# A vision tower in one kernel: weights and identity loaded first, expert-weight pieces dealt as 6, 8 and 22, and the last four half copies issued on ScalarE's queue

## The chip, the cores and the metric

The kernel runs on one core of one Trainium2 chip. The metric is the device time of one execution in microseconds (us), median over runs. A core has TensorE (PE), VectorE (DVE), ScalarE (ACT), GpSimd (POOL) and SyncE (SP), each with its own instruction queue, executed in order, and 16 DMA engines that they share. Engines wait for one another by semaphores.

## The reference

64 images of 96x96x3 are cut into 36 patches of 768 numbers. Everything is float32.

```
z = layernorm(patches) @ W_proj + b_proj           # 64 x 36 x 256
h = concat(cls, layernorm(z)) + pos_emb            # 64 x 37 x 256
x = layernorm(h)
q = up(x @ Wd_q) + rope(...)                       # latent attention, 16 heads of 16
k = up(x @ Wd_kv) + rope(x @ Wk_r)
v = (x @ Wd_kv) @ Wu_v
h = h + softmax(q k' / scale) v @ Wo + bias
x = layernorm(h)
h = h + sum over the 2 best of 8 experts:          # FFN 256 -> 1024 -> 256
    weight * layernorm(x + (gelu(x Wi) * sigmoid(x Wg)) Wo) * gamma + beta
```

## The kernel before

Three images (111 token rows) make a group, there are 22 groups, and in the token phase two groups make a pair (PAIRS = 11). The stages follow each other:

- **Start.** w_proj (768x256) is loaded in two halves, three blocks of 128 rows on SyncE's queue (line 386) and three on ScalarE's (746). ScalarE scales its six blocks by the first layernorm's gain (753), TensorE makes a bias row of it (1364) and column sums (1369), and VectorE subtracts a share of the sums (998). `w_ready` then releases the first token product and SyncE's loads of expert weights.
- **Token phase** (`tokens_in` and `phase1`). For each pair s: TensorE multiplies the patch columns with the weights (1380, 24 matmul records), ScalarE squares the patch rows for their variance (740), VectorE normalizes twice and adds the embeddings, ScalarE normalizes again, and TensorE turns the result (1390). Patch rows and columns are loaded three pairs ahead on ScalarE's queue. Product s waits until VectorE has read product s-2, and VectorE's step s waits for ScalarE's squares of s-1.
- **Turn stage.** In six chunks c (one image of each group's three, half the groups) TensorE makes the latents' products (1419, 1424), ScalarE copies the latents (`latents`, 764 and 766), TensorE goes on from them (1431, 1434), VectorE applies the rotation for keys (half m = 2c) and queries (m = 2c+1) (`rope_half`, 1024 to 1034), GpSimd adds and so "turns" each half (590, 592), and SyncE copies it into `keys` or `queries` in four DMAs (`move_turned`, 437). There are four `turned` buffers, and two of `rot`, so VectorE's half m waits for the turning of m-2, and GpSimd's half m for the copies of m-4. From half 1 on the copies also wait for the end of the token phase's buffers (`x1T_ready`).
- **Attention** (`phase3`). A software pipeline over the 22 groups: `lay_queries`, scores, maximum and subtraction, exponential, sums, transposes, values, projection, layernorm, logits. `turned_in(eng, half)` waits for the copies; VectorE calls `turned_in(v, 1)` at s = 2, before it touches group 1, since later buffers lie over the turned ones.
- **Routing and experts.** 44 slots of 128 tokens run through their expert's weights. These stages are not touched.

The expert weights are needed as a rounded high part and a rest. Six experts' weights are split beside the other stages, in 36 pieces of 512 KB. SyncE loads piece q (`load_part`, 398) into one of four `raw_part` buffers; ScalarE rounds it (`round_part`, 699) into one of three `hi_part` buffers; GpSimd subtracts (`lower_part`, 577); SyncE stores both (`store_part`, 404 and 406). The load of piece q waits for the low store of q-4, the rounding of q for the high store of q-3. In the kernel before 9 pieces are dealt in the token phase (one in each step from s = 2), 6 in the turn stage (9 at half 0, then 10 to 14 at halves 2, 3, 4, 6 and 7) and 21 in attention, one per group. After its pieces SyncE asks for the first expert's weights (`first_weights_0`, 472), which ScalarE rounds after the last group (837).

The order of each engine's work is written out by hand; what stands behind a waiting instruction on the same engine waits too.

## Time and profile before

| | us |
|---|---|
| median of 3 runs | 817.96 (817.57 to 817.99) |
| profiled execution | 823.2, span 821.4 |
| TensorE busy | 748.7, 91% of the span |
| VectorE busy | 564.2 |
| ScalarE busy | 454.6 |
| GpSimd busy | 403.9 |
| first token product starts | 19.31 |
| token phase ends on TensorE | 94.5 |
| VectorE starts group 1 of attention | 180.19 |

The profiled execution carries the profiler, so its time stands a little above the median. All times of the trace are counted from its first instruction. In a timeline a line is start, duration, engine, line of the kernel, operation, output and input, count, and in brackets the idle time before it and what ended it. PE MATMUL records are pipelined, and a float32 matmul leaves two of them. SPq and ACTq are the issuing of DMAs.

### The profile page before, as it was taken

How to read it: one execution, taken by the hardware profiler on the slowest of the kernel's cores; microseconds unless marked ns; L12 is line 12 of the kernel's file. 1: busy time of each engine (PE TensorE's matmuls, PEld its weight loads, DVE VectorE, ACT ScalarE, POOL GpSimd, SP SyncE). 2: the span in 40 equal slices, each digit the busy share in tenths (PEclk: the TensorE clock that was granted, in tenths of full speed). 3: DMA queues.
4: the chain of work that ended last, by engine and by line, in shares of the span. 5: the costliest groups of instructions: out<-in, count | busy, mean ns of one | idle time of the engine just before them, and what ended most of it. 6: DMA issues, size and time to landing. Idle time of an engine off the chain costs nothing.

```text
span 821.4 us, 17099 instructions
## 1 busy us (share of the span) xinstructions
PE 748.7 (91%) x4304; PEld 625.1 (76%) x4305; DVE 564.2 (69%) x1566; ACT 454.6 (55%) x934; POOL 403.9 (49%) x440
## 2 busy tenths in 40 slices
PE   4998789879999999899999999997999999999981
PEld 3776545469898888468888888886888888888871
DVE  1685796447788887887676766774667677667762
ACT  1454733337687775455566655564555566656540
POOL 5132346567667663013445545552555455555533
PEclk9998989978999999989999999999999999999995
DMA  9999925877787777555859317547211124741111
GB/s 305 304 357 382 328 97 169 287 247 287 240 261 251 258 230 260 176 198 226 322 161 360 72 28 251 179 146 265 45 26 27 26 33 171 274 139 28 27 22 13
DMA packets 51069, 153.55 MB, mean 187 GB/s; under 512 B 9700, under 2 KB 25188, under 8 KB 44596
## 3 DMA queue, kind: packets, MB, share of 16 engines
q1 hardware_dynamic: 39156, 125.54, 42.5%
q0 software_dynamic: 8448, 11.72, 8.1%
q10 hardware_dynamic: 3392, 15.47, 5.4%
q8 instruction: 27, 0.44, 0.2%
q14 instruction: 46, 0.38, 0.1%
HBM read 98.99 MB, written 48.71 MB: 180 GB/s over the span
## 4 chain that ended last, share of the span: by engine, by line
PE 67%; DMA 12%; DVE 11%; issue 4%; SPq 3%; ACT 2%; POOL 1%; ACTq 0%; DVEq 0%; POOLq 0%
PE banks L1598 9%; PE banks L1600 8%; PE banks L1599 8%; PE banks L1616 5%; PE banks L1617 5%; PE banks L1618 5%; PE banks L1607 4%; DMA weight_lo<-raw_part 4%; PE banks L1463 3%; PE banks L1492 3%; PE banks L1502 3%; DMA raw_part<-expert_weights 3%; DMA up_sb<-weight_hi 2%; PE banks L1380 2%; DMA up_sb<-expert_rows 2%
## 5 line engine op out<-in xcount | busy, mean ns | idle before, releaser
L889 ACT ACTIVATE hid<-banks 128x512 f32<-128x512 f32 x88 | 52.6, 598 | 171.2 <-PE banks L1600 171.1
L1598 PE MATMUL banks<-up_sb,xsT_hi 128*128 x352 | 142.2, 404 | 5.7 <-issue 3.4
L1600 PE MATMUL banks<-up_sb,xsT_lo 128*128 x352 | 137.7, 391 | 0.0
L1599 PE MATMUL banks<-up_sb,xsT_hi 128*128 x352 | 137.6, 391 | 0.0
L577 POOL TENSOR_TENSOR raw_part<-raw_part,hi_part 128x512 fp32r<-128x512 f32 x72 | 90.0, 1270 | 71.0 <-DVE resid L965 37.0
L1276 DVE SCALAR_TENSOR_TENSOR hid<-gate_sb,hid 128x512 f32<-128x512 f32 x88 | 75.3, 855 | 68.9 <-ACT gate_sb L890 67.5
L1616 PE MATMUL banks<-down_sb,hidT_hi 128*128 x352 | 104.2, 296 | 2.7 <-ACT banks L884 2.6
L1617 PE MATMUL banks<-down_sb,hidT_hi 128*128 x352 | 100.5, 286 | 0.0
L1618 PE MATMUL banks<-down_sb,hidT_lo 128*128 x352 | 100.5, 285 | 0.0
L667 POOL TENSOR_TENSOR y_norm<-y_norm,down_sb 128x256 f32<-128x256 f32 x44 | 32.9, 748 | 117.0 <-DVE y_norm L1320 117.0
L675 POOL DMA_INDIRECT out<-y_out,x_token x44 | 70.4, 1599 | 36.7 <-POOL y_out L672 33.9
L1598 PEld LDWEIGHTS banks<-up_sb,xsT_hi 128*128 128x128 f32 x352 | 66.3, 188 | 18.3 <-issue 7.3
L1600 PEld LDWEIGHTS banks<-up_sb,xsT_lo 128*128 128x128 f32 x352 | 66.1, 188 | 14.3
L1599 PEld LDWEIGHTS banks<-up_sb,xsT_hi 128*128 128x128 f32 x352 | 66.4, 189 | 10.7
L1380 PE MATMUL banks<-w_scaled,xT 128*111 128x257 f32 x264 | 62.3, 394 | 11.1 <-DVE z_sb L970 9.9
L1616 PEld LDWEIGHTS banks<-down_sb,hidT_hi 128*128 128x128 f32 x352 | 68.4, 194 | 3.3 <-issue 3.1
L1617 PEld LDWEIGHTS banks<-down_sb,hidT_hi 128*128 128x128 f32 x352 | 68.4, 194 | 0.0
L1618 PEld LDWEIGHTS banks<-down_sb,hidT_lo 128*128 128x128 f32 x352 | 68.2, 194 | 0.0
L1380 PEld LDWEIGHTS banks<-w_scaled,xT 128*111 128x111 f32 x264 | 47.3, 182 | 24.3 <-issue 13.0
L1281 DVE SCALAR_TENSOR_TENSOR hidT_lo<-banks,hidT_hi 128x512 fp32r<-128x512 f32 x88 | 60.0, 682 | 1.7 <-ACT hidT_hi L895 1.6
L654 POOL DMA_INDIRECT xs<-x_rows,x_token x40 | 43.4, 1085 | 30.7 <-POOL x_token L652 26.9
L877 ACT ACTIVATE banks<-up_sb 128x512 f32 x88 | 55.4, 629 | 4.5 <-issue 4.5
(219 smaller groups left out, 1711.1 us busy)
## 6 DMA issues: line engine op xcount, KB each, us to landing
raw_part<-expert_weights SPq DMA_DIRECT2D x36, 512.0 KB, 6.1
weight_hi<-hi_part SPq DMA_DIRECT2D x36, 512.0 KB, 5.1
weight_lo<-raw_part SPq DMA_DIRECT2D x36, 512.0 KB, 4.1
up_sb<-weight_hi SPq DMA_DIRECT2D x12, 1024.0 KB, 7.2
up_sb<-weight_lo SPq DMA_DIRECT2D x12, 1024.0 KB, 10.1
up_sb<-expert_rows SPq DMA_DIRECT2D x8, 1024.0 KB, 14.2
x_in<-patch_rows ACTq DMA_DIRECT2D x11, 672.0 KB, 10.3
xT<-patch_cols ACTq DMA_DIRECT2D x11, 666.0 KB, 9.2
```

The lines of the kernel that those rows point to most:

```text
L577: ins = pool.tensor_tensor(part.bitcast(f32r), part, hi_part[:, q % HI_BUFFERS, i * 512:(i + 1) * 512].bitcast(f32), ALU.subtract)
L675: pool.indirect_dma_start(out=out, out_offset=bass.IndirectOffsetOnAxis(ap=x_token[:, buf, :], axis=0), in_=y_out[:, par, :], in_offset=No ...
L877: A(bank[2 * c][:, :], up_sb[:, ds(at + U_BIAS_UP, 512)].bitcast(f32), ACT.Copy)
L1276: v.scalar_tensor_tensor(hid[:, c, :], gate_sb[:, c, :], 1.0, hid[:, c, :], ALU.add, ALU.mult).then_inc(S["hid_ready"], 1)
L1281: v.scalar_tensor_tensor(hidT[1][:, par, 4 * c:4 * c + 4, :], bank[4 + c][:, :].rearrange("p (k n) -> p k n", k=4), 0.5, hidT[0][:, par, 4 ...
L1380: ins = mm(bank[2 * par + i][0:ROWS, 0:ZCOLS], xT[:, s % X_AHEAD, i, k, :], w_scaled[:, k, :], start=(k == 0), stop=(k == 5))
L1598: mm(dst, xsT[0][:, par, k, :], up_weight(e, t, 0, at, 512), start=False, stop=True, skip_group_check=True)
L1599: mm(dst, xsT[0][:, par, k, :], up_weight(e, t, 1, at, 512), start=False, stop=True, skip_group_check=True)
L1600: ins = mm(dst, xsT[1][:, par, k, :], up_weight(e, t, 0, at, 512), start=False, stop=True, skip_group_check=True)
L1616: mm(y_bank, hidT[0][:, par, k, :], down_weight(e, 0, k * DIM, DIM), start=False, stop=True, skip_group_check=True)
L1617: mm(y_bank, hidT[0][:, par, k, :], down_weight(e, 1, k * DIM, DIM), start=False, stop=True, skip_group_check=True)
L1618: ins = mm(y_bank, hidT[1][:, par, k, :], down_weight(e, 0, k * DIM, DIM), start=False, stop=True, skip_group_check=True)
```

## The change

- SyncE loads its half of w_proj before colb, then waits for both halves before it loads the identity (128 of the constants' columns) and two row tiles. The other constants are loaded after the token phase. ScalarE loads patch rows 0 behind the scaling.
- ScalarE signals each scaled block, and TensorE sums them one by one, after 14 products of ones with ones. The bias product and the two row sums on VectorE move behind the first pair.
- Pieces: 0 to 5 in the token phase; 6 and 7 (`TAIL_PARTS`), rounded by ScalarE around its first step after the latents of c = 0 and lowered by GpSimd before it turns anything; 8 to 13 at halves 0, 1, 2, 3, 5 and 6; 22 from piece 14 on in attention.
- SyncE copies halves 0 to 7. ScalarE copies 8 and 9 after the last latents, 10 after `lay_queries(0)`, 11 after `lay_queries(1)`, each with four DMAs, ahead of attention.
- The two memsets of `probs` and `v_blocks` are done behind half 10 rather than behind all. Waits for the last turned half stand at ScalarE's pT copies and at VectorE's step 2 in their place.

```diff
--- before.py
+++ after.py
@@ -51,9 +51,10 @@
 PART_BEGIN = 2
-PARTS_TOKENS = PAIRS - PART_BEGIN
-TURN_PARTS = {0: 9, 2: 10, 3: 11, 4: 12, 6: 13, 7: 14}
-PARTS_BEFORE = 15
+PARTS_TOKENS = 6
+TURN_PARTS = {0: 8, 1: 9, 2: 10, 3: 11, 5: 12, 6: 13}
+TAIL_PARTS = (6, 7)
+PARTS_BEFORE = 14
 X_AHEAD = 3
...
@@ -256,7 +257,7 @@
         S = {n: sem(n) for n in (
-            "const_loaded colb_loaded wproj_loaded rows_loaded tiles_loaded weights_loaded part_hi part_lo "
+            "const_loaded ident_loaded colb_loaded wproj_loaded wproj_more rows_loaded tiles_loaded weights_loaded part_hi part_lo "
             "zeroed mv_set ones_set "
...
@@ -382,11 +383,13 @@
         def _(sp):
+            sp.dma_start(wproj_sb[:, 0:3, :], w_proj[0:384, :].rearrange("(k p) n -> p k n", p=128)).then_inc(S["wproj_loaded"], 16)
             sp.dma_start(colb[:, :], cols_pack).then_inc(S["colb_loaded"], 16)
-            sp.dma_start(wproj_sb[:, 0:3, :], w_proj[0:384, :].rearrange("(k p) n -> p k n", p=128)).then_inc(S["wproj_loaded"], 16)
+            sp.wait_ge(S["wproj_loaded"], 16)
+            sp.wait_ge(S["wproj_more"], 16)
+            sp.dma_start(ident, consts[:, 0:128]).then_inc(S["ident_loaded"], 16)
             sp.dma_start(rowb[:, :], rows_pack[0:2 * DIM].partition_broadcast(128)).then_inc(S["rows_loaded"], 16)
             sp.dma_start(tiles_sb[:, :, :], row_tiles).then_inc(S["tiles_loaded"], 16)
-            sp.dma_start(const[:, :], consts).then_inc(S["const_loaded"], 16)
 
...
@@ -437,13 +440,16 @@
             sp.wait_ge(S["keys_zeroed"], 1)
-            for m in range(2 * CHUNKS):
+            sp.dma_start(const[:, 128:], consts[:, 128:]).then_inc(S["const_loaded"], 16)
+            for q in TAIL_PARTS:
+                parts(q)
+            for m in range(2 * CHUNKS - 4):
                 if m == 1:
+                    parts(TURN_PARTS[0])
+                    parts(TURN_PARTS[1])
                     sp.wait_ge(S["x1T_ready"], PAIRS)
-                if m == 0:
-                    parts(TURN_PARTS[m])
                 move_turned(m)
-                if m > 0 and m in TURN_PARTS:
+                if m > 1 and m in TURN_PARTS:
                     parts(TURN_PARTS[m])
...
@@ -596,6 +602,11 @@
 
+                    if m == 2 * CHUNKS - 2:
+                        need_first(pool, "turned_c", 2 * m + 2)
+                        need_first(pool, "rope_ps", 8 * (CHUNKS - 1) + 2)
+                        pool.memset(probs[:, :, HEADS * TOKENS:], 0.0).then_inc(S["attn_zero"], 1)
+                        pool.memset(v_blocks[:, :, :, HEADS:, :], 0.0).then_inc(S["attn_zero"], 1)
                     if m in (2 * PER_GROUP + 2, 2 * PER_GROUP + 3):
...
@@ -606,13 +617,11 @@
 
+            for q in TAIL_PARTS:
+                lower_part(q)
             for c in range(CHUNKS):
...
 
-            pool.wait_ge(S["turned_c"], 4 * CHUNKS)
-            pool.wait_ge(S["rope_ps"], 8 * CHUNKS)
-            pool.memset(probs[:, :, HEADS * TOKENS:], 0.0).then_inc(S["attn_zero"], 1)
-            pool.memset(v_blocks[:, :, :, HEADS:, :], 0.0).then_inc(S["attn_zero"], 1)
             pool.wait_ge(S["bias_ready"], 1)
...
@@ -743,15 +752,17 @@
 
-            act.dma_start(wproj_sb[:, 3:6, :], w_proj[384:768, :].rearrange("(k p) n -> p k n", p=128)).then_inc(S["wproj_loaded"], 16)
+            act.dma_start(wproj_sb[:, 3:6, :], w_proj[384:768, :].rearrange("(k p) n -> p k n", p=128)).then_inc(S["wproj_more"], 16)
             load_cols(0)
-            load_rows(0)
             act.wait_ge(S["colb_loaded"], 16)
             A(table_end[0:1, 0:1], colb[0:1, 0:1], ACT.Sqrt, scale=0.0)
-            act.wait_ge(S["wproj_loaded"], 32)
-            for k in range(6):
-                ins = A(w_scaled[:, k, 0:DIM], wproj_sb[:, k, :], ACT.Copy, scale=colb[:, 10 + k:11 + k])
-            ins.then_inc(S["w_scaled_c"], 1)
+            act.wait_ge(S["wproj_more"], 16)
+            for k in (3, 4, 5):
+                A(w_scaled[:, k, 0:DIM], wproj_sb[:, k, :], ACT.Copy, scale=colb[:, 10 + k:11 + k]).then_inc(S["w_scaled_c"], 1)
+            act.wait_ge(S["wproj_loaded"], 16)
+            for k in (0, 1, 2):
+                A(w_scaled[:, k, 0:DIM], wproj_sb[:, k, :], ACT.Copy, scale=colb[:, 10 + k:11 + k]).then_inc(S["w_scaled_c"], 1)
+            load_rows(0)
             load_cols(1)
...
@@ -768,6 +779,19 @@
                 phase1(s)
+            def move_turned(m):
+                c, q = divmod(m, 2)
+                half, image = divmod(c, PER_GROUP)
+                here = slice(half * CHUNK, half * CHUNK + CHUNK)
+                need(act, "turned_c", 2 * m + 2)
+                for hp in range(2):
+                    for h in range(2):
+                        at = image * PAIR_ROWS + 2 * hp + h
+                        rows = slice(at, at + PAIR_ROWS - 3, 4)
+                        to = queries[rows, :, here] if q else keys[rows, :, hp, here]
+                        act.dma_start(to, turned[hp * 64:hp * 64 + 64, m % TURNED, h, :]).then_inc(S[f"moved{m % TURNED}"], 16)
+
             def lay_queries(g):
...
@@ -779,15 +803,25 @@
                 latents(c)
+                if c == 0:
+                    round_part(TAIL_PARTS[0])
                 if c < 3:
                     phase1(PAIRS + 1 + c)
+                if c == 0:
+                    round_part(TAIL_PARTS[1])
                 if c == 3:
...
                         round_part(TURN_PARTS[m])
+                if c == CHUNKS - 1:
+                    move_turned(2 * c - 2)
+                    move_turned(2 * c - 1)
             lay_queries(0)
+            move_turned(2 * CHUNKS - 2)
             lay_queries(1)
+            move_turned(2 * CHUNKS - 1)
+            act.wait_ge(S["const_loaded"], 16)
 
...
@@ -800,6 +834,7 @@
                     need(act, "pv_ps", g - 1)
+                    need(act, "turned_c", 4 * CHUNKS)
                     need(act, "pT_ps", 2 * g + 1)
...
@@ -992,17 +1027,18 @@
             v.wait_ge(S["ones_set"], 2)
-            v.wait_ge(S["w_scaled_c"], 1)
+            v.wait_ge(S["w_scaled_c"], 6)
             v.wait_ge(S["sums_ps"], 1)
...
                                        w_scaled[:, k:k + 3, 0:DIM], ALU.mult, ALU.add).then_inc(S["w_ready"], 1)
-            v.wait_ge(S["tiles_loaded"], 16)
-            v.wait_ge(S["rows_loaded"], 16)
-            v.tensor_tensor(add_rows[:, :], tiles_sb[0:ROWS, 1, :], tiles_sb[0:ROWS, 2, :], ALU.add).then_inc(S["rows_ready"], 1)
-            v.wait_ge(S["c_ps"], 1)
-            v.tensor_tensor(c_row[:, :], bank[7][0:ROWS, 0:DIM], b_proj[:, :], ALU.add).then_inc(S["rows_ready"], 1)
-            v.wait_ge(S["rows_ready"], 2)
+            def rows_of_sums():
+                v.wait_ge(S["tiles_loaded"], 16)
+                v.wait_ge(S["rows_loaded"], 16)
+                v.tensor_tensor(add_rows[:, :], tiles_sb[0:ROWS, 1, :], tiles_sb[0:ROWS, 2, :], ALU.add).then_inc(S["rows_ready"], 1)
+                v.wait_ge(S["c_ps"], 1)
+                v.tensor_tensor(c_row[:, :], bank[7][0:ROWS, 0:DIM], b_proj[:, :], ALU.add).then_inc(S["rows_ready"], 1)
+                v.wait_ge(S["rows_ready"], 2)
 
...
@@ -1035,6 +1071,8 @@
                 phase1(s)
+                if s == 0:
+                    rows_of_sums()
                 if s == 5:
...
@@ -1046,6 +1084,7 @@
 
+            v.wait_ge(S["const_loaded"], 16)
             third = cst(C_THIRD, ROWS)
...
@@ -1131,7 +1170,7 @@
                     turned_in(v, 1)
-                    v.wait_ge(S["attn_zero"], 4)
+                    v.wait_ge(S["turned_c"], 4 * CHUNKS)
                 phase3(s)
...
@@ -1358,16 +1397,20 @@
             mm, tr = pe.matmul, pe.transpose
-            pe.wait_ge(S["wproj_loaded"], 32)
-            pe.wait_ge(S["colb_loaded"], 16)
-            for k in range(6):
-                ins = mm(bank[7][0:ROWS, 0:DIM], colb[:, 16 + k:17 + k].broadcast_to([128, ROWS]), wproj_sb[:, k, :], start=(k == 0), stop=(k == 5))
-            ins.then_inc(S["c_ps"], 1)
+            pe.wait_ge(S["ones_set"], 1)
+            for _ in range(14):
+                mm(bank[5][:, 0:128], ones_sb[:, :], ones_sb[:, :], start=True, stop=True)
             pe.wait_ge(S["ones_set"], 2)
-            pe.wait_ge(S["w_scaled_c"], 1)
-            for k in range(6):
-                ins = mm(bank[6][:, 0:DIM], ones_sb[:, :], w_scaled[:, k, 0:DIM], start=(k == 0), stop=(k == 5))
+            for i, k in enumerate((3, 4, 5, 0, 1, 2)):
+                pe.wait_ge(S["w_scaled_c"], i + 1)
+                ins = mm(bank[6][:, 0:DIM], ones_sb[:, :], w_scaled[:, k, 0:DIM], start=(i == 0), stop=(i == 5))
             ins.then_inc(S["sums_ps"], 1)
+            def rows_of_bias():
+                pe.wait_ge(S["colb_loaded"], 16)
+                for k in range(6):
+                    ins = mm(bank[7][0:ROWS, 0:DIM], colb[:, 16 + k:17 + k].broadcast_to([128, ROWS]), wproj_sb[:, k, :], start=(k == 0), stop=(k == 5))
+                ins.then_inc(S["c_ps"], 1)
 
...
@@ -1400,9 +1443,11 @@
                 tokens_in(s)
+                if s == 0:
+                    rows_of_bias()
                 if s == 3:
                     bias_and_router()
-                    pe.wait_ge(S["const_loaded"], 16)
+                    pe.wait_ge(S["ident_loaded"], 16)
                 turn_tokens(s - 4)
...
@@ -1441,6 +1486,7 @@
 
+            pe.wait_ge(S["const_loaded"], 16)
             pe.wait_ge(S["rope_c"], 12 * CHUNKS - 8)
...
```

## Rows read from the trace of the kernel before

**Rows 1.** ScalarE's, TensorE's and VectorE's timeline of the start: start us, us, engine line op
```profile
9.77 0.51 ACT L753 ACTIVATE w_scaled<-wproj_sb,colb 128x256 f32<-128x256 f32 x1 [5.94 <-DMA wproj_sb<-w_proj]
...
9.79 5.46 PE L1364 MATMUL banks<-wproj_sb,colb 128*111 128x256 f32 x12 [9.79 <-DMA wproj_sb<-w_proj]
...
15.04 3.01 PE L1369 MATMUL banks<-w_scaled,ones_sb 128*128 128x256 f32 x12
...
18.20 1.82 DVE L998 SCALAR_TENSOR_TENSOR w_scaled<-banks,w_scaled 128x768 f32<-128x768 f32 x2 [17.09 <-PE banks L1369]
```

**Rows 2.** DMA issues of the whole run: tile, queue, count, KB each, us to landing
```profile
up_sb<-expert_weights SPq DMA_DIRECT2D x4, 1024.0 KB, 6.2
...
wproj_sb<-w_proj ACTq DMA_DIRECT2D x1, 384.0 KB, 3.5
```

**Rows 3.** TensorE's timeline from 0 to 200 us
```profile
19.31 16.07 PE L1380 MATMUL banks<-w_scaled,xT 128*111 128x257 f32 x72 [1.25 <-DVE w_scaled L998]
...
79.73 5.38 PE L1380 MATMUL banks<-w_scaled,xT 128*111 128x257 f32 x24
...
89.09 5.44 PE L1380 MATMUL banks<-w_scaled,xT 128*111 128x257 f32 x24 [3.60 <-DVE z_sb L970]
...
151.08 2.12 PE L1431 MATMUL banks<-latT,wk_sb 128*128 128x407 f32 x4 [3.70 <-ACT latT L766]
153.00 4.14 PE L1434 MATMUL banks<-ctq,wq_sb 128*128 128x407 f32 x8
...
163.82 2.90 PE L1434 MATMUL banks<-ctq,wq_sb 128*128 128x407 f32 x8
```

**Rows 4.** windows: stretch, length, engines' busy us, granted clock, DMA share, GB/s
```profile
2.00:4.00 2.00, 0.00 (x0) 0.00 (x0) 0.00 (x0) 1.49 (x2) 2.00 (x1) 1.00 0.79 251
4.00:6.00 2.00, 0.00 (x0) 0.00 (x0) 0.00 (x0) 0.00 (x0) 2.00 (x1) 1.00 1.07 416
...
10.00:12.00 2.00, 2.00 (x5) 1.48 (x6) 0.00 (x0) 2.00 (x6) 2.00 (x1) 1.00 1.04 379
...
20.00:22.00 2.00, 2.00 (x11) 1.59 (x10) 1.56 (x8) 0.21 (x1) 0.00 (x0) 1.00 0.60 165
...
50.00:55.00 5.00, 4.38 (x23) 3.44 (x22) 3.86 (x16) 2.69 (x7) 0.36 (x1) 1.00 1.02 401
```

**Rows 5.** the chain that ended last, token phase: start us, us, what
```profile
68.13 12.77 DMA raw_part<-expert_weights
```

**Rows 6.** ScalarE's timeline from 0 to 200 us
```profile
71.54 1.06 ACT L699 ACTIVATE hi_part<-raw_part 128x1024 fp32r<-128x1024 f32 x1 [3.50 <-DMA raw_part<-expert_weights]
...
80.98 1.06 ACT L699 ACTIVATE hi_part<-raw_part 128x1024 fp32r<-128x1024 f32 x1 [4.52 <-DMA raw_part<-expert_weights]
...
148.99 1.06 ACT L699 ACTIVATE hi_part<-raw_part 128x1024 fp32r<-128x1024 f32 x1 [5.92 <-DMA raw_part<-expert_weights]
...
170.11 0.70 ACT L812 ACTIVATE probs<-work 111x592 f32<-111x592 f32 x1 [5.83 <-POOL work L615]
```

**Rows 7.** SyncE's timeline, first and last group of half copies after 120 us
```profile
128.82 2.58 SPq L437 DMA_DIRECT2D queries<-turned  x4
...
174.10 2.58 SPq L437 DMA_DIRECT2D queries<-turned  x4
```

**Rows 8.** GpSimd's timeline, a piece lowered and the last half turned
```profile
111.63 2.50 POOL L577 TENSOR_TENSOR raw_part<-raw_part,hi_part 128x512 fp32r<-128x512 f32 x2 [4.42 <-ACT hi_part L699]
...
168.69 0.90 POOL L592 TENSOR_TENSOR turned<-rot 128x407 f32<-128x407 f32 x1
```

**Rows 9.** the chain that ended last, end of the turn stage
```profile
176.07 3.83 DMA queries<-turned
```

**Rows 10.** VectorE's timeline, the start of group 1
```profile
180.19 0.78 DVE L1092 TENSOR_REDUCE top<-banks 111x16 f32<-111x592 f32 x1 [8.29 <-DMA queries<-turned]
```

**Rows 11.** timeline of the end of attention, SyncE and ScalarE
```profile
320.27 0.37 SPq L472 DMA_DIRECT2D up_sb<-expert_weights  x1
...
334.39 3.70 ACT L837 ACTIVATE up_sb<-up_sb 128x2048 fp32r<-128x2048 f32 x2
```

## The prediction, made before the change ran

> **What bounds the kernel now.** I read the page first (its 40 slices say that the first 200 us are the uneven part; TensorE and the DMA engines take turns at being full), then the chain of waits, then the timelines of TensorE, ScalarE, SyncE and GpSimd up to 200 us. The change leaves the routing and the expert slots alone, so all but its last point lies there. Four things hold that part up.
>
> First the start. Scaling w_proj begins at 9.77, when the half that SyncE issues behind colb is in (ScalarE's half took 3.5 to land). The bias product (line 1364) takes 5.46 us, the column sums (1369) 3.01, the centring 1.1, and the first token product starts at 19.31 [rows 1 to 3].
>
> Second, the token phase is bound by transfers. From 50 to 55 us, as in every such stretch from 22 to 85, the DMA share is at 1; only from 20 to 22 it dips to 0.60 [rows 4]. The chain goes through 12.77 us of one piece's load [rows 5]. ScalarE waits for loaded pieces with the rest of its step behind them: piece 5 is rounded at 71.54, piece 6 at 80.98 after 4.52 of waiting [rows 6]. So token product 9 starts at 79.73, but product 10 only at 89.09, after 3.60 of idling [rows 3]. An undisturbed product takes 5.44, a step about 5.9.
>
> Third, the turn stage (keys and queries). ScalarE waits 5.92 for piece 14 and rounds it at 148.99, with the latents queued behind; TensorE idles 3.70 and then runs two groups at the lower pace [rows 3, 6].
>
> Fourth, SyncE's queue. From 128.82 to 176.7 it issues nearly without a pause: eleven half copies (2.6 to 3.6 us each) and five pieces (about 3 each). GpSimd ends the last half at 169.6, its copies are issued from 174.10 to 176.7 and land at 179.9, and VectorE starts group 1 at 180.19 after 8.29 of waiting [rows 7 to 10]. From there the attention groups run at TensorE's own pace of 6.2 to 6.6.
>
> **The start.** Now the SyncE half of w_proj goes first, colb second; the bulk of the constants (676.5 KB less 64 KB of identity) and patch rows 0 come later. Both halves of w_proj and the first patch columns are 1.47 MB. At 251 GB/s from 2 to 4 us and 416 from 4 to 6 [rows 4] they are through at 6.3; colb lies behind the SyncE half, and nothing is scaled without it. So scaling starts at 6.4 (bounds 4.3, ScalarE's half alone, and 9.8) and its six instructions, 0.42 apart, end at 8.9. The column sums follow block by block, 0.5 a block at the pace of line 1369. Fourteen products of 128 columns stand ahead of them from 1.1 us on: 3.5 us at that pace, 6.4 at the pace of line 1364. I take 7.5 for their end, 10.5 for the sums, 11.7 for the first token product: 7.6 earlier, bounds 5 and 10. The bias product moves behind token product 0, where it costs TensorE twelve records of 0.25, 3.0; so product 1 ends 4.6 earlier, not 7.6.
>
> What makes line 1364 slower (0.455 a record) than 1369 (0.25) the granted clock does not show: it reads 1.00 (the 2.4 GHz level) from 10 to 12 us, in the slow products, as from 20 to 22 in the fast ones [rows 1, 4]. The Trainium skill, "TensorE: Matmul & The Clock Gate", section "What's actually happening", says that the array starts at the lower of its rates and that activity releases it; by it the fourteen products do what they are for. Were it not so, six blocks would take 5.5 instead of 3.0, and 2.5 us of the start would be lost.
>
> **The token phase.** These 4.6 us are not carried over, because the DMA engines are full. What counts is when piece 5 is in. The bytes ahead of it are the same but for 0.63 MB of constants, 1.8 us at 350 GB/s; and the dip at 20 to 22 us (0.4 of 2 us, 0.8) closes, since the first pieces are released with the earlier weights. So piece 5 is rounded 2.6 earlier, bounds 0 and 7.6. Pieces 6 and 7 are no longer rounded in this phase. Without piece 6 token product 10 follows product 9: 79.73 + 5.44 + 0.3 = 85.5 instead of 89.09, 3.6 gained, 1.5 at the least if a patch transfer takes its place. Together 6.2.
>
> **The turn stage.** Pieces 6 to 9 now stand in c=0, 10 and 11 in c=1, 12 in c=2, 13 in c=3; GpSimd lowers each in 2.50 [rows 8]. Shifted by the 6.2, VectorE wants its third half at 110.2 (it began it at 116.4) and for it the first half must be turned; GpSimd lowers piece 6 at 97, piece 7 when ScalarE has rounded it behind its step, from 105.4 to 107.9, and turns the half by 109.7. The second is due at 114.2 and turned, behind piece 8, at 114.0. So the lowerings just fit, and by the sixth half GpSimd has caught up. I count 0, bounds 0 and 3. Piece 11 is loaded once piece 8's low half is stored behind the first half's copies: issued at 113.7, there at 119, and the latents behind its rounding are wanted at 122: 0. Piece 14 leaves the stage: TensorE's 3.70 go, and 4.14 less 2.90 and about 0.6 of slow running [rows 3]: 5.5, bounds 0 and 5.5.
>
> SyncE keeps eight halves and four pieces, 33 us of issuing, and is done before the last half is turned. The last half's copies go out on ScalarE when GpSimd is done: 2.6 to issue and 3.83 to land, 6.4 instead of the 10.6 between 169.6 and 180.19, so 4.2. But ScalarE now issues four halves (10.3 us), and behind the last stand the rounding of piece 14 (1.06) and the exponential of group 0, which used to come at 170.11, far ahead of the landing; now it is 1 to 2 us behind the last issue, and the first probabilities, their transposes and the pT copies ahead of group 1's exponential follow it. I count 2.0 against the change, bounds 0 and 6. The two memsets that this exponential waited for move ahead of it, at no cost. The new waits of VectorE (const_loaded, the last turned half) end before its wait for the copies.
>
> The Trainium skill, "DMA: Bandwidth & Descriptors", section "Issuing engines are not separate DMA queues", says that a second issuing engine saves only the sequencer's time to initiate. The landing of 3.83 bears on it [rows 9]; by the rule it stays, and a reader who expects it to shrink would count up to 3.8 more.
>
> **The end of attention.** It now holds 22 pieces. The first expert's weights are asked for at 320.27, behind the stores of the last piece; one more piece, a group later, moves that by up to 6. ScalarE rounds them at 334.39, some 8 us after they can have landed (such loads took 6.2 in the median), so most is covered: I count 0.7, bounds 0 and 4 [rows 2, 11]. GpSimd's extra 2.5 and ScalarE's 1.06 fall beside groups at TensorE's pace.
>
> **Sum.** 6.2 + 5.5 + 4.2 - 2.0 - 0.7 = 13.2. The profiled execution took 823.2 around its span of 821.4, so it would take 810.0; the median of the runs is 5.2 below it: 804.8.
>
> **Rivals.** *Only the turn stage gains.* The patch tiles are asked for earlier and take their turn ahead of the pieces, so piece 5 is no earlier, and another transfer fills the place of piece 6. For it speaks the full DMA share. Then 7.0 plus 0 to 1.5: 810.
>
> *The transfers bind less than I think.* The start's 4.6 are kept whole and 3.6 come on top, 8.2, or 802.8; where piece 5's own wait of 3.50 goes too [rows 6], 799.3. Against it the same share speaks.
>
> *The new deal starves the turn stage (slower).* Before, two of its six roundings waited for their loads, and the one of 5.92 cost TensorE 5.5. Now pieces 9 to 12 are rounded directly ahead of latents, with loads issued behind copies and GpSimd's lowerings, and only 3 us to spare for piece 11. Each that comes as late as piece 14 did costs 5.5. One gives 810.3, two 815.8, and from the third on (821.3) the kernel is slower; all four give 827.
>
> *It does not do what it says.* The last copies wait for ScalarE as they did for SyncE (2.0 becomes 6), the start drowns in the full transfers (6.2 becomes 1.5), and the end costs its 4: 817 to 818.
>
> **Numbers.** Forecast 0.58, only the turn stage 0.17, transfers that bind less 0.12, starved turn stage 0.08, no effect 0.05. What can be told from no change is 0.2%, 1.6 us. From the cases: faster 0.89, within 0.04, slower 0.07. The range 798 to 812 takes in the first three and the starved stage with one stall.
>
> **What would show it.** The first product of line 1380 near 11.7; the sixth piece rounded near 69; the last token product from 83 to 88; TensorE's six c steps without an idle of 3 us ahead of line 1431; the last half's copies on ScalarE's queue within 1 us of GpSimd's last sum, and VectorE's second group near 164 to 167. The prediction is wrong if the last token product ends after 92, if line 1431 or 1434 waits for latents, or if ScalarE waits for the first expert's weights after attention.

## The result, and the profile after

The changed kernel is slower: 828.57 us in the median of 4 runs (825.55 to 831.90), beside 817.77 for the kernel before in the same runs (814.09 to 817.99). The ratio is 1.0135, with a 95% interval of 1.0100 to 1.0171. Forecast were 804.8 and a range of 798 to 812. The profiled execution took 831.9 with a span of 830.1, 8.7 more than the one of before; its granted clock is 0.950, before's 0.958. The line numbers of the changed kernel are 3 to 46 higher than before's: the token product is line 1423 (1380), rounding 708 (699), `move_turned` 440 on SyncE (437) and 793 on ScalarE, the scores 1509 (1463), the exponential 847 (812), the x2 store 464 (458).

The start did what it should, and the token phase threw it away. TensorE's timeline after; these lines answer [rows 1, 3]:

```profile
1.12 6.12 PE L1402 MATMUL banks<-ones_sb 128*128 128x128 f32 x28 [1.12 <-DVE w_scaled L967]
7.08 2.76 PE L1406 MATMUL banks<-w_scaled,ones_sb 128*128 128x256 f32 x12
11.08 5.44 PE L1423 MATMUL banks<-w_scaled,xT 128*111 128x257 f32 x24 [1.25 <-DVE w_scaled L1033]
...
40.58 7.13 PE L1423 MATMUL banks<-w_scaled,xT 128*111 128x257 f32 x24
51.02 7.12 PE L1423 MATMUL banks<-w_scaled,xT 128*111 128x257 f32 x24 [2.93 <-DVE z_sb L1005]
...
82.04 5.44 PE L1423 MATMUL banks<-w_scaled,xT 128*111 128x257 f32 x24 [0.47 <-DVE z_sb L1005]
87.78 5.44 PE L1423 MATMUL banks<-w_scaled,xT 128*111 128x257 f32 x24
...
157.50 2.90 PE L1479 MATMUL banks<-ctq,wq_sb 128*128 128x407 f32 x8
166.42 3.24 PE L1509 MATMUL banks<-keys,work 96*111 96x74 f32 x16 [6.03 <-ACT work L801]
```

The first token product starts at 11.08 (before 19.31), but the last ends at 93.2 (before 94.5). Three of the products between (from 40.58, 51.02 and 74.06) take 7.12 instead of 5.44, behind idle times; the granted clock is 0.50, the level of 1.2 GHz, from 42 to 44 us and from 52 to 54. What they wait for stands in SyncE's and ScalarE's timelines:

```profile
13.21 0.47 SPq L401 DMA_DIRECT2D raw_part<-expert_weights  x1
...
14.19 5.61 SPq L421 DMA_DIRECT2D wq_sb<-wq  x1
19.85 2.71 SPq L422 DMA_DIRECT2D wk_sb<-wk  x1
22.60 8.39 SPq L423 DMA_DIRECT2D router_row<-rows_pack  x1
...
33.65 8.05 SPq L401 DMA_DIRECT2D raw_part<-expert_weights  x1
```

```profile
43.33 1.06 ACT L708 ACTIVATE hi_part<-raw_part 128x1024 fp32r<-128x1024 f32 x1 [10.25 <-DMA raw_part<-expert_weights]
...
73.92 1.06 ACT L708 ACTIVATE hi_part<-raw_part 128x1024 fp32r<-128x1024 f32 x1 [3.05 <-DMA raw_part<-expert_weights]
```

From the sixth load on, five of SyncE's issue instructions take 2.6 to 8.4 us, where the same loads of before took 0.5 to 0.8. That they wait for the transfers ahead of them is my reading; the profile names no releaser. Piece 1, asked for at 13.21, is there at 43.33, 30 us later. Piece 5 is rounded at 73.92; before it was 71.54 [rows 6], and I had said 69. The last token product ends after 92, which was one of my signs of being wrong.

In the turn stage TensorE ends its last product at 160.4, 6.3 earlier than before, and the stall ahead of piece 14 (3.70) is no longer in the stage. Group 0's scores start at 166.42, at the same time as before. ScalarE, SyncE and GpSimd there, where [rows 7, 8] stood:

```profile
153.59 4.12 ACTq L793 DMA_DIRECT2D keys<-turned  x4
157.76 6.93 ACTq L793 DMA_DIRECT2D queries<-turned  x4
164.89 0.46 ACT L801 ACTIVATE work<-queries 32x296 f32<-32x296 f32 x1 [10.70 <-DMA keys<-turned]
...
173.77 2.58 ACTq L793 DMA_DIRECT2D queries<-turned  x4
...
177.44 0.68 ACT L847 ACTIVATE probs<-work 111x592 f32<-111x592 f32 x1
```

```profile
152.84 2.59 SPq L440 DMA_DIRECT2D keys<-turned  x4
...
160.23 6.46 SPq L440 DMA_DIRECT2D queries<-turned  x4
```

```profile
171.98 0.91 POOL L596 TENSOR_TENSOR turned<-rot 128x407 f32<-128x407 f32 x1 [7.99 <-DMA queries<-turned]
```

Laying group 0's queries (L801) stands behind two halves' issuing, and SyncE's own half 7 takes 6.46 for its four DMAs instead of 2.6 to 3.6. GpSimd waits for it 7.99 before the last half. The exponential of group 0 comes at 177.44, 7.3 later than before [rows 6]. VectorE starts group 1 at 179.23, hardly before the 180.19 of before and far from my 164 to 167, and group 2 at 188.00 (before 185.02). So the 6.3 us are gone by group 3 (192.25; before 191.77).

The last group's scores start at 317.70, 0.6 *earlier* than before (318.31). So all of the profiled difference, 8.7 us and 0.6 more, arises behind them. SyncE, VectorE and TensorE at the end, beside [rows 11]:

```profile
320.88 0.34 SPq L409 DMA_DIRECT2D weight_lo<-raw_part  x1
...
326.49 0.37 SPq L478 DMA_DIRECT2D up_sb<-expert_weights  x1
...
329.21 1.09 SPq L464 DMA_DIRECT2D x_rows<-x  x2
```

```profile
341.30 0.41 DVE L1119 TENSOR_SCALAR x<-resid,mv,rs_all 111x256 f32<-111x256 f32 x1 [5.16 <-DMA x_rows<-x]
```

```profile
346.98 0.90 PE L1590 MATMUL banks<-lg,const 111*111 111x168 f32 x2 [4.75 <-DVE lg L1213]
...
349.57 2.08 PE L1579 MATMUL banks<-up_sb,const 128*128 128x512 f32 x2
351.44 1.92 PE L1580 MATMUL banks<-up_sb,const 128*128 128x512 f32 x2
```

SyncE holds the order of its queue: the last piece's low store waits for GpSimd until 320.88, so the x2 stores (the normalized rows, x2 in the kernel) behind it are late, and the one of step 23 is issued at 329.21, right behind the first expert's 4.4 MB. It lands 11.5 us after its issue has ended, at 341.20, and VectorE needs its buffer for the last normalization. In the kernel before the same store stands behind the same weights and is no faster, but it is issued 6.2 us earlier. SyncE in before:

```profile
323.01 0.98 SPq L458 DMA_DIRECT2D x_rows<-x  x2
```

By the semaphore's updates in that trace it lands at 335.34, 11.8 us after its issue, and the normalization starts at 336.80 with no wait. The slack was 1.5 us, and the 22nd piece asks for 6.2. Behind the wait TensorE's products run at the lower clock: 1.92 instead of 1.02, granted clock 0.50 from 345 to 355 us. From the logits right behind the normalization (337.14 before, 341.64 after) to the first expert product it takes 33.3 us before and 37.1 after.

### The profile page after: what moved, and what is told of

Same layout as the page of the kernel before. It is cut to its first block, busy times and chain, and to the rows that moved or that the text cites. A ratio compares the mean times of both kernels' runs of the same rounds, so it can differ in the third digit from the quotient of the medians.

```text
span 830.1 us, 17161 instructions
## 1 busy us (share of the span) xinstructions
PE 755.2 (91%) x4332; PEld 630.8 (76%) x4333; DVE 565.7 (68%) x1566; ACT 454.3 (55%) x934; POOL 404.3 (49%) x440
## 4 chain that ended last, share of the span: by engine, by line
PE 63%; DMA 13%; DVE 10%; issue 5%; SPq 3%; ACT 2%; POOL 2%; ACTq 1%; DVEq 0%; POOLq 0%
PE banks L1644 9%; PE banks L1646 8%; PE banks L1645 8%; DMA raw_part<-expert_weights 5%; PE banks L1662 5%; PE banks L1663 5%; PE banks L1664 5%; PE banks L1653 4%; DMA up_sb<-expert_rows 4%; PE banks L1509 3%; PE banks L1548 2%; PE banks L1538 2%; DMA x_rows<-x 2%; DMA weight_lo<-raw_part 2%; PE banks L1557 1%
## 5 line engine op out<-in xcount | busy, mean ns | idle before, releaser
L1423 PE MATMUL banks<-w_scaled,xT 128*111 128x257 f32 x264 | 64.6, 405 | 9.6 <-DVE z_sb L1005 8.3
L708 ACT ACTIVATE hi_part<-raw_part 128x1024 fp32r<-128x1024 f32 x36 | 38.1, 1063 | 38.8 <-DMA raw_part<-expert_weights 33.9
L1653 PE MATMUL banks<-const,hid 128*128 128x128 f32 x352 | 53.2, 274 | 5.3 <-DVE hid L1315 5.3
## 6 DMA issues: line engine op xcount, KB each, us to landing
xT<-patch_cols ACTq DMA_DIRECT2D x11, 666.0 KB, 10.4
```

The lines of the kernel that those rows point to most:

```text
L1423: ins = mm(bank[2 * par + i][0:ROWS, 0:ZCOLS], xT[:, s % X_AHEAD, i, k, :], w_scaled[:, k, :], start=(k == 0), stop=(k == 5))
L1653: ins = tr(bank[4 + c][:, k * 128:(k + 1) * 128], hid[:, c, k * 128:(k + 1) * 128], ident)
```

## The experiments

The times are medians of 12 runs (6 of e10, e12 and e17, 7 of e11). The ratio to the kernel before in the same set decides; it comes from the single runs and is not the quotient of the medians. Before itself had medians of 814.76, 816.79, 818.31, 816.60 and 815.36 in the five sets. SyncE's order of the x2 store and the first expert's weights is called "store first" where the store leads.

| kernel | us | ratio to before | 95% |
|---|---|---|---|
| after + store first (e1) | 820.69 | 1.0042 | 1.0009 to 1.0076 |
| before + 22 pieces (e2) | 817.72 | 1.0027 | 0.9995 to 1.0059 |
| before + copies on ScalarE (e3) | 820.61 | 1.0068 | 1.0037 to 1.0100 |
| before + new start (e4) | 817.80 | 1.0039 | 1.0011 to 1.0067 |
| before again (e5) | 814.24 | 0.9995 | 0.9967 to 1.0022 |
| before + 22 + store first (e6) | 811.68 | 0.9938 | 0.9908 to 0.9969 |
| after + store first, SyncE copies (e7) | 813.47 | 0.9973 | 0.9941 to 1.0006 |
| e6 + new start (e8) | 814.97 | 0.9979 | 0.9948 to 1.0011 |
| e1 + queries laid first (e9) | 819.26 | 1.0016 | 0.9990 to 1.0043 |
| e8 + later release (e10) | 812.92 | 0.9918 | 0.9888 to 0.9948 |
| e6 + deal 6, 8, 22 (e11) | 811.75 | 0.9925 | 0.9893 to 0.9957 |
| e8 + late weights later (e12) | 811.00 | 0.9896 | 0.9863 to 0.9929 |
| e8 again (e13) | 812.45 | 0.9961 | 0.9929 to 0.9992 |
| e6 + late weights later (e14) | 811.07 | 0.9927 | 0.9899 to 0.9955 |
| e7 + late weights later (e15) | 809.08 | 0.9924 | 0.9896 to 0.9951 |
| e12 again (e16) | 812.76 | 0.9952 | 0.9920 to 0.9984 |
| after + products in the wait (e17) | 825.89 | 1.0115 | 1.0069 to 1.0160 |
| before + store first (e18) | 816.37 | 1.0008 | 0.9982 to 1.0035 |

Runs 1 to 4, 5 to 8, 9 to 12, 13 to 16 and 17 to 18 were sets, and the changed kernel itself ran before the first of them. An interval holds within its set. One and the same kernel stood at 0.9979 and 0.9961 in two sets (e8, e13) and at 0.9896 and 0.9952 in two others (e12, e16), so a difference between sets can be off by half a per cent.

**The parts alone.** e1 swaps two lines of the changed kernel in SyncE's `phase3`:

```diff
-                if s == GROUPS + 1:
-                    first_weights_0()
                 if live(s - NORM_LAG - 1) and s - NORM_LAG - 1 < GROUPS - X2_LATE:
                     store_x2(s - NORM_LAG - 1)
+                if s == GROUPS + 1:
+                    first_weights_0()
```

> The changed kernel, but at the step in which SyncE asks for the first expert's weights it first stores the normalized rows x2 of that step. Theory 1 (the small store stuck behind 4.4 MB of weights is what the end loses): the store lands near 331 to 333 instead of 341.2, VectorE's last normalization starts at 336 with no wait (it waited 5.16), and TensorE's counts behind it do not fall to the half clock; 8 us come back, about 820.5. Theory 2 (the 22nd piece simply holds SyncE six us longer and the weights themselves are late): the weights are asked for at least a store later, nothing comes back, 828 to 830. Theory 3 (only the wait goes, the clock stays low because TensorE idles anyway): 5 back, 823.5.

e2 changes the deal of the kernel before:

```diff
-TURN_PARTS = {0: 9, 2: 10, 3: 11, 4: 12, 6: 13, 7: 14}
-PARTS_BEFORE = 15
+TURN_PARTS = {0: 9, 2: 10, 3: 11, 4: 12, 6: 13}
+PARTS_BEFORE = 14
```

> The kernel before with one line changed: piece 14 leaves the turn stage, so that 22 pieces stand in attention. Theory 1 (the end pays for the 22nd piece): up to 5.5 won in the turn stage, 8.7 lost behind attention, so 820 to 824 and VectorE waits about 5 for the x2 store near 336. Theory 2 (the end's loss comes from something else in the change, such as the later queue of ScalarE): the turn stage's 5.5 stay, 812.5. Theory 3 (nothing of the turn stage's stall reaches the first groups): 826.

e3 takes the last copies alone (with the memsets and the two waits of the change):

```diff
-            for m in range(2 * CHUNKS):
+            for m in range(2 * CHUNKS - 4):
...
+                if c == CHUNKS - 1:
+                    move_turned(2 * c - 2)
+                    move_turned(2 * c - 1)
             lay_queries(0)
+            move_turned(2 * CHUNKS - 2)
             lay_queries(1)
+            move_turned(2 * CHUNKS - 1)
```

> The kernel before with only the last four half copies moved to ScalarE's queue, and the two memsets and waits that go with them. By the forecast's step (4.2 less 2.0) 2.2 are won, 815.6. Theory 1, from the trace of the changed kernel (group 0's queries and exponential come later by some 7 us, group 1's are no earlier): within 1 us of before, or up to 4 slower, 817 to 822.

e4 takes the start alone: first loads, scaling block by block, products of ones, the bias behind pair 0, the other constants behind the token phase.

> The kernel before with only the new start (weights and identity first, warm-up products, bias product behind pair 0, the other constants after the token phase), with nine pieces in the token phase. Theory 1 (the eight us are drowned because SyncE's loads pile up in full queues): first token product at 11.1, last token product's end within 2 us of before's 94.5, 816 to 818. By the forecast's step (piece 5 rounded 2.6 earlier) 815.2. Rival (the piece deal, not the queue, ate the start's gain): token phase ends 5 to 8 earlier, 810 to 813.

Theory 1 of e1 holds: in its trace the store is issued at 325.80, ahead of the weights, lands 1.5 us after its issue by the semaphore's updates, and the normalization starts at 335.61 with no wait. VectorE's line of e1, beside the one at 341.30 above:

```profile
335.61 0.41 DVE L1119 TENSOR_SCALAR x<-resid,mv,rs_all 111x256 f32<-111x256 f32 x1
```

The ratio falls by 0.93%, between two sets. e2's trace has the other half of the proof, the wait in the kernel before with one piece moved:

```profile
325.09 0.42 DVE L1080 TENSOR_SCALAR x<-resid,mv,rs_all 111x256 f32<-111x256 f32 x1 [4.88 <-DMA x_rows<-x]
```

From the start of the last group's scores to the end of the span the three traces with 22 pieces and the old order take 510.6 to 512.4 us (after, e2, e17), and the seventeen others 502.9 to 505.3. So this stretch is 5 to 9.5 us longer wherever the order is the old one and the pieces are 22, and nowhere else.

The other three parts are each a loss or level: the pieces 0.27% (interval to both sides of 0), the copies 0.68%, the start 0.39%. Their sum is 1.34%, and the whole change costs 1.35%; with 0.3% of uncertainty on each, that they meet so closely is luck. The copies' 0.68% are 5.5 us, a little over the 4 of Theory 1; my forecast's gain of 2.2 is excluded by the interval.

**Putting them together.**

> The kernel before, once more, to have its trace from the same chip as the others of this set. Expected within 0.2% of before, and by its trace an end of the token phase and of the turn stage as in the kernel with one line changed (88.3 and 152), if those differences from the trace of before (94.5 and 166.7) are the execution's and not the edit's; 94 and 160 or later if they are the edit's.

> The kernel before with piece 14 moved to attention (22 pieces there) and, in the step of the first expert's weights, the x2 store ahead of them. Theory 1 (the 22nd piece wins in the turn stage and its whole cost is the store stuck behind the weights): 5 or more below the kernel with the 22 pieces alone (which stood 0.27% above before), so 0.4 to 0.7% below before, 809 to 812. Rival (the end's cost is late weights, not the store): no better than the 22 pieces alone, 817.

> The changed kernel with the x2 store ahead of the first expert's weights and with all twelve halves copied by SyncE again. If the copies on ScalarE's queue are what is left of the loss (5.5 by the run that had them alone): 815, level with before. If SyncE's own backlog is as bad (the forecast's 4.2 less 2.0 was right in this surrounding): 823.

> The kernel before with the new start, 22 pieces in attention (nine still in the token phase, five in the turn stage) and the x2 store ahead of the weights; copies on SyncE. If the parts add: 3 above the kernel with 22 pieces and the store alone (the start cost 0.39% by itself), 813 to 815. If the start is worth what the forecast said (2.6 with nine pieces), 3 below it, 807 to 809.

e5 settles how a single trace may be read. Its profiled execution of the unchanged kernel took 810.6, not 823.2; the last token product ends at 89.0 instead of 94.5 and group 3's scores start at 180.3 instead of 191.8. From there to the end of the span it is 628.6 us, and 629.6 in the trace of before. So 5 us in the token phase and 6 more in the turn stage are what one execution may have beside another, and only the ratios size a part. The 6.3 us by which the changed kernel left the turn stage earlier are of that size too. The end of attention can lack its slack as well, since in e5 VectorE waits a moment for the same store:

```profile
322.29 0.41 DVE L1080 TENSOR_SCALAR x<-resid,mv,rs_all 111x256 f32<-111x256 f32 x1 [0.31 <-DMA x_rows<-x]
```

The pair e5 and e4 also shows the start: in e5 the token products run from 17.7 to 89.0, in e4 from 10.75 to 89.6; seven us earlier in, none earlier out.

e6 is 0.89% under e2 (between two sets), as Theory 1 says: the whole cost of the 22nd piece was the store. e7 agrees on the copies: 0.69% under e1, again between two sets. By e6 and e8, of one set, the start costs 0.41%. e7 and e8 differ in the deal of the pieces (6, 8 against 9, 5) and in where two memsets stand, and are level. The parts add within their intervals. SyncE and ScalarE in e7, where one queue copies everything:

```profile
153.45 3.54 SPq L440 DMA_DIRECT2D queries<-turned  x4
157.03 2.74 SPq L440 DMA_DIRECT2D keys<-turned  x4
159.82 2.58 SPq L440 DMA_DIRECT2D queries<-turned  x4
```

```profile
150.25 2.79 ACT L801 ACTIVATE work<-queries 32x296 f32<-32x296 f32 x6
...
159.87 0.70 ACT L842 ACTIVATE probs<-work 111x592 f32<-111x592 f32 x1 [5.75 <-DVE work L1129]
```

and the same places in e1, with two queues at it:

```profile
152.01 6.18 ACTq L793 DMA_DIRECT2D keys<-turned  x4
158.23 7.50 ACTq L793 DMA_DIRECT2D queries<-turned  x4
165.93 0.46 ACT L801 ACTIVATE work<-queries 32x296 f32<-32x296 f32 x1 [13.32 <-DMA queries<-turned]
```

```profile
155.27 9.46 SPq L440 DMA_DIRECT2D queries<-turned  x4
```

The queries are laid at 150.25 in e7 and at 165.93 in e1. A half takes 2.6 to 3.5 us to issue from SyncE alone (e7), and 6.2, 7.5 and 9.5 from the two queues at once (e1). All the same the two together are no slower. The work to compare is halves 7, 8 and 9 with one piece's two stores and one load. From one queue it takes 11.6 us in e7 (150.83 to 162.40), 12.0 in e6, 12.6 in e5 and 12.9 in before; from two queues 13.7 in e1 (152.01 to 165.73), 13.1 after, 12.1 in e3, 11.8 in e17 and 10.4 in e9. So the second queue brings nothing that can be told. But it takes its share from half 7, which is SyncE's and which GpSimd needs for its last half. The Trainium skill, "DMA: Bandwidth & Descriptors", section "Issuing engines are not separate DMA queues", says that a second engine saves only the time to initiate; here not even that is saved.

**Why the copies and the start lose.** e9 lets ScalarE lay group 0's queries ahead of copies 8 and 9; e10 lets SyncE ask for pieces and weights only when token product 0 is through; e11 gives e6 the deal 6, 8 and 22 with the old start; e12 moves five loads of e8 (wd, wq, wk, router's row, rope) behind the stores of piece 3.

```diff
--- e9, against e1
-                if c == CHUNKS - 1:
-                    move_turned(2 * c - 2)
-                    move_turned(2 * c - 1)
             lay_queries(0)
+            move_turned(2 * CHUNKS - 4)
+            move_turned(2 * CHUNKS - 3)
--- e10, against e8
             sp.wait_ge(S["w_ready"], 2)
+            sp.wait_ge(S["z_ps"], 1)
```

> The changed kernel with the x2 store ahead of the weights (0.42% above before by itself) and ScalarE laying group 0's queries before it issues copies 8 and 9, not behind them. Theory A (the copies cost because group 0's queries and exponential queue behind 15 us of issuing on ScalarE): lay_queries(0) near 150, and the 0.7% that the copies cost come back, 0.9960 to 0.9985 of before. Theory B (two queues issuing at once slow each other, so that half 7's copies and with them GpSimd's last half are 9 us later than with SyncE alone): group 1 is as late as it was, at most 2 us come back, 1.002 to 1.004.

> The new start with 22 pieces and the x2 store ahead of the weights, copies on SyncE, but SyncE asks for the expert pieces and the other weights only when token product 0 is through (near 16.2 instead of 11.3). Theory A (the start costs because the weights are asked for in the same microseconds as the patch tiles, and SyncE's issues then stall for 5 to 9 us each): no issue of SyncE before 30 us takes over 1, the token phase ends 3 earlier than in that kernel (90.6), and the time falls by 0.3 to 0.5%, to 0.994 of before or below. Theory B (the loss is from the constants moved behind the token phase or from the order of the first loads): no change, 0.998.

> Pieces dealt as 6, 8 and 22 with the old start, copies on SyncE, x2 store ahead of the weights. If the parts add (with the new start this deal and the one of 9, 5 and 22 were level, and the start cost 0.4%): 0.994 of before, level with the kernel that has 9, 5 and 22. If taking pieces 6 and 7 out of the token phase is worth the forecast's 3.6 where the start does not disturb it: 0.990.

> As the new start with 22 pieces and the x2 store ahead of the weights, but the five loads of late weights (wd, wq, wk, the router's row, rope; 0.95 MB in packets of 1 KB and less) are issued behind piece 3 instead of ahead of piece 2. Theory A (these loads in the first 30 us are what stalls SyncE's queue and delays pieces 1 and 2): piece 1 rounded near 32 instead of 39.7 and 0.3 to 0.5% less, 0.994 of before. Theory B (the same bytes cost the same wherever they stand): 0.998. A third possibility: the latents of chunk 0 wait for them, above 1.0.

e9 stands at 1.0016, and Theory A's 0.9960 to 0.9985 lies outside its interval. Whether anything came back is not shown: 0.26% lie between it and e1, of another set. SyncE's half 7 still takes 6.54 in its trace and GpSimd waits 7.37 for it. But the edit moved only the laying of the queries. The exponential of group 0 still stands behind the last half's copies:

```profile
166.65 2.58 ACTq L793 DMA_DIRECT2D queries<-turned  x4
...
170.32 0.68 ACT L846 ACTIVATE probs<-work 111x592 f32<-111x592 f32 x1
```

So e9 does not rule the order on ScalarE out, and e3, the run that had the copies alone, speaks for it. SyncE and ScalarE in e3:

```profile
157.47 3.59 SPq L437 DMA_DIRECT2D queries<-turned  x4
```

```profile
169.76 0.46 ACT L791 ACTIVATE work<-queries 32x296 f32<-32x296 f32 x1 [10.11 <-DMA queries<-turned]
...
177.36 0.68 ACT L832 ACTIVATE probs<-work 111x592 f32<-111x592 f32 x1
```

Half 7 takes 3.59 there, GpSimd does not wait for it and ends its last half at 168.7 (before 169.6), and yet 0.68% are lost. VectorE starts group 1 at 179.41, about as before (180.19), but group 2 only at 187.92 (before 185.02), since group 0's exponential is 7.3 late. In e3 what comes late is ScalarE's own work behind its issues; after, in e1 and in e9 GpSimd's wait for half 7 comes on top. How the 5.5 us divide between the two stays open.

e10's time fell, but not in the way Theory A said; SyncE's lines of e10:

```profile
18.80 4.26 SPq L421 DMA_DIRECT2D wq_sb<-wq  x1
...
26.19 7.36 SPq L423 DMA_DIRECT2D router_row<-rows_pack  x1
```

The stalls are nearly as long (2.3 to 7.4), the token phase ends at 91.2 (90.6 in e8). In e12's trace they are gone (no issue before 60 us takes over 1), piece 1 is rounded at 37.98 (39.72 in e8), and the ratio was the lowest of all. But e8 had run in another set, so the next four are one set.

> The new start, 22 pieces, the x2 store ahead of the weights and the copies on SyncE, once more, beside the next three. Expected as it stood in its own set, 0.998 of before (815); below 0.994 if the difference to the kernels with later weights came from the sets and not from the edit.

> The kernel before with 22 pieces and the x2 store ahead of the weights (0.9938 by itself), with the five late loads behind piece 3. Theory A (the late loads only hurt where the new start throws them among the patch tiles): 0.993 to 0.994, no gain; the new start with late loads is then worth 0.4%. Theory B (they cost in either start): 0.987 to 0.990, and the start itself is worth nothing.

> The changed kernel with its three faults mended: x2 store ahead of the weights, all copies on SyncE, late loads behind piece 3; its start and its deal of 6, 8 and 22 stay. If the deal is neutral, level with the same kernel with 9, 5 and 22 pieces (0.990); if taking pieces 6 and 7 out of the full token phase is worth something once the start no longer chokes, 0.985 to 0.988.

> The new start with the late loads behind piece 3, 22 pieces of which nine in the token phase, x2 store first, copies on SyncE, once more beside the kernel without the late loads' move. Theory A (late loads are the start's cost): 0.5 to 0.8% under it. Rival (difference between the sets): within 0.2% of it.

e13 and e16 stand 0.09% apart: the rival holds, and moving the late weights is worth nothing that can be measured. Most of e12's 0.8% was the difference between sets; e10 ran in e12's set, so its 0.6% against e8 isn't shown either. e14 against e16 puts the new start at 0.25% of cost, e6 against e8 at 0.41%, e4 at 0.39%, all of one sign, though the first of the three alone is within its noise. e16, without the long issue instructions, is level with e13, which has them, so they are not what the start loses by. e11 is level with e6 (between two sets), so no gain or loss of the deal of the first 14 pieces is seen in either start. e15, the changed kernel with its end and its copies mended, is 0.76% faster than before and, between two sets, 2.1% under the change as made. It is not to be told from e6, e11 and e14.

**The end's clock and a control.** e17 puts three products of 512 columns, whose result nobody reads, into TensorE's wait ahead of the counts; e18 swaps the two lines of e1 in the kernel before.

> The changed kernel with three products of 512 columns whose result nobody reads put into TensorE's wait ahead of the routing's counts (it idled 4.75 there). The wait for the x2 store stays. Theory A (5.2 of the end's loss is the wait, some 3 the half clock behind TensorE's idling): the counts' records take 0.54 and the products behind them 1.02 where they took 1.7 to 2.0, the first slot's products come 2 to 3 earlier behind the normalization, 825.5 to 827. Theory B (the clock is low for what went before the idle, not for the idle): the records keep 1.7 to 2.0, 828.5. If the three products overrun the wait, up to 1 is lost again.

> The kernel before with the x2 store ahead of the first expert's weights and nothing else. Theory A (before had no wait for a store at the end, so nothing to win; the 0.6% of the kernel with 22 pieces and this order come from the piece that left the turn stage): within 0.2% of before. Rival (the order is worth something in any kernel): 0.994 to 0.997 of before.

```profile
339.52 2.74 PE L1585 MATMUL banks<-const 128*128 128x512 f32 x6
343.90 0.54 PE L1592 MATMUL banks<-lg,const 111*111 111x168 f32 x2 [1.64 <-DVE lg L1213]
...
345.41 1.90 PE L1579 MATMUL banks<-up_sb,const 128*128 128x512 f32 x2
347.10 1.91 PE L1580 MATMUL banks<-up_sb,const 128*128 128x512 f32 x2
348.81 1.14 PE L1579 MATMUL banks<-up_sb,const 128*128 128x512 f32 x2
```

TensorE in e17: the counts take 0.54 a pair of records (0.90 after), the products behind them run at the lower clock for 4 us instead of 6. From VectorE's logits to the first expert product it takes 35.3 instead of 37.1, before 33.3. e2 has the same wait without the added products and takes 36.45, and the kernels without a wait take 33.1 to 34.6 from one trace to the next. So of the 3.8 us behind the wait the added products bring back 1 to 2, by single traces. Theory A is half right: the counts keep their pace, the products behind them do not, and its size was 3. The ratio moved by 0.2%, within its interval, so no gain in time is shown. e18 is level with before, because without the 22nd piece the store lands in time in either place. e6 is 0.62% under before in its own set, 5.1 us, and 0.70% or 5.7 under e18; that is what moving piece 14 out of the turn stage wins.

## Why the prediction was wrong, step by step

Three terms of the sum failed: the end of attention (0.7 lost, measured 7.3 to 7.6), the last half's copies (2.2 won, measured 5.5 lost) and the token phase (6.2 won, where the start costs 2.0 to 3.3 and the deal wins nothing). The fourth, piece 14, held.

- *First token product at 11.7, nothing lost to a slow array:* right, 11.08. The fourteen products of ones ran at the slow pace (6.12, where I had 3.5 or 6.4) and the sums behind them at the fast one, 2.76; the bias product, moved behind pair 0, took 2.75 instead of 5.46.
- *Piece 5 rounded 2.6 earlier:* this step failed. In this trace it comes 2.4 later, and the new start by itself costs 2.0 to 3.3 us. I counted the bytes ahead of piece 5 and left the rate as it was. Of e6 and e8, which differ in the start alone, these are the transfers from 20 to 40 us:

```profile
DMA packets 3384, 7.25 MB, mean 363 GB/s; under 512 B 1039, under 2 KB 2063, under 8 KB 3383
```

```profile
DMA packets 1963, 5.82 MB, mean 291 GB/s; under 512 B 417, under 2 KB 991, under 8 KB 1961
```

  With the new start (the second) 1.43 MB less are moved while the DMA share is full in both, 3.7 us at the 385 GB/s of the next 20 us. Piece 5 is rounded at 69.53 instead of 66.19, and the last token product ends at 90.6 instead of 86.9. But e6 is a quick one of its kind. In this stretch seven traces with the old start and its order of loads moved 5.9 to 7.4 MB, before's own the least (5.88), and nine with the new start 5.3 to 6.2. So a lower rate goes with the new start, and its size is not settled by one pair. Why the rate drops is open. It isn't the late weights (e13, e16), and with the later release (e10) the rate was 306 all the same.
- *Product 10 follows product 9 once piece 6 is out, 3.6:* it does, 87.78 behind 82.04 and 5.44. But the deal is worth nothing in the runs (e7 and e8, e11 and e6). I had read the 3.60 of idling from one execution; in e5, the same kernel, TensorE idled 0.80 there. That the transfer, made later, takes back in the turn stage what it gives here is possible and not shown.
- *Piece 14's stall goes, 5.5:* right, 5.1 (e6 against before) or 5.7 (against e18). The 3.70 of idling stand in e5 as well, with 3.67.
- *Lowerings just fit, 0:* TensorE idled 1.59 and 2.38 in chunk 1, ScalarE waited 5.96 and 5.56 for pieces 11 and 13, yet its last product came 6.3 earlier, 5.0 of them within the stage (67.2 us behind the last token product, before 72.2). So they were small against the rest.
- *Last half's copies 4.2 earlier, less 2.0 for ScalarE's queue:* this step failed. The copies cost 5.5 us, a swing of 7.7. I counted ScalarE's issuing of four halves as 10.3 us; it took 18.7. I priced its queue at the exponential alone, while `lay_queries(0)` stood behind the same issues, and group 0's exponential came 7.3 later. And I let the last copies start "when GpSimd is done" and took GpSimd's time as given, but it waited 7.99 for SyncE's half 7. If the 4.2 are granted, ScalarE's queue cost 9.7, and my bounds on it were 0 and 6.
- *The end of attention, 0.7, bounds 0 and 4:* this step failed too, and is a miss of nearly 7 us: it costs 7.3 to 7.6 (0.89 to 0.93%). I looked at who waits for the weights that come later (ScalarE, who had 8 us to spare) and not at what is queued behind them on SyncE: the x2 store, for which VectorE has a wait. In before that store landed 1.5 us ahead of its use, so of the up to 6 us that I let the piece move the weights, all but 1.5 had to show.
- *The rivals:* the starved turn stage, my slower case, did not happen. "It does not do what it says" named all three places of the loss, but let the start and the copies end at no gain and the end at 4. With what the runs gave them, the sum is 3.2 (start) + 5.5 (copies) + 7.3 (store) - 5.7 (piece 14) = 10.3 slower; measured are 10.8, closer than the parts are known.
- *The median stands 5.2 below the profiled execution:* that is this one execution's distance, and the profiler doesn't make it. e5's profiled execution was the fastest of its 12, and e6's and e7's lay below their medians too. The trace that I read everything from was a slow one of its kind.

## What to carry to other kernels

A step that puts one more item into an in-order queue has to be priced for everything behind that item, the small stores above all, and against the slack that each has: here two swapped lines were worth 0.9% with the 22nd piece and nothing without it. Starting earlier in a stage that the transfers fill, or issuing from a second queue, brings nothing by itself, and can cost. Where one execution differs from the next by 5 us, take each part alone and in several runs before crediting it.

## What the runs showed of the hardware

- The same loads took 0.33 to 0.8 us each to issue in before (SyncE from 20.05 to 25.74), and after, where both queues load at once, five of them took 2.6 to 8.4 (14.19 to 41.70). The mechanism is not shown.
- A store of 111 KB issued behind 4.4 MB on the same queue landed after 11.5 us (after) and 11.8 (before), and after 1.5 where it was issued ahead of them (e1).
- A half copy's four issues took 2.6 to 3.7 us from one queue and 3.6 to 9.5 when two queues issued, and the same batch of copies and piece transfers 11.6 to 12.9 us from one queue and 10.4 to 13.7 from two.
- TensorE's clock can fall behind an idle rather than in it. In e17, with 1.64 us idle ahead of the counts, these still took 0.54 at a granted clock of 1.00, and the two products behind them 1.90 and 1.91 at 0.50 (346 to 349 us), where 1.02 is the pace at 2.4 GHz. After, with 4.75 us idle, the granted clock was 0.50 from 345 us on, within the idle.
